# Statistics of the first row tiles redistributed between VectorE and ScalarE, w1 rounding between GpSimd and VectorE, and the convolution moved inside layer 2

### What does this kernel compute?

```python
def _quantize(W):
    gamma = jnp.mean(jnp.abs(W))
    return jnp.clip(jnp.round(W / (gamma + EPS)), -1.0, 1.0)

def _L0_ffn_ref(x, W1, b1, W2, b2):          # W1 2048x512, W2 512x2048
    h = jax.nn.relu(jnp.einsum('bsd,fd->bsf', x, _quantize(W1)) + b1)
    return jnp.einsum('bsf,df->bsd', h, _quantize(W2)) + b2

def _L0_xattn_ref(inputs, memory, conv_w, conv_b, conv_units, short_units, rate):
    conv_mem, short_mem = memory[:, :conv_units], memory[:, -short_units:]
    compression = conv(short_mem[:, :t], conv_w, window_strides=(rate,)) + conv_b
    new_short = jnp.concatenate([short_mem[:, t:], inputs], axis=1)
    new_conv = jnp.concatenate([conv_mem[:, tc:], compression], axis=1)
    return jnp.concatenate([new_conv, new_short], axis=1)

# x: 4 x 2048 x 512, ctx_1024: 4 x 77 x 512
x = x + _L0_xattn_ref(ctx_1024, _layernorm(x), conv_w, conv_b, 1024, 1024, 4)
x = x + _L0_ffn_ref(_layernorm(x), W1, b1, W2, b2)
```

### What was edited?

- The first tile of g0 is taken through both statistics, normalised and turned before the second transfer of rows is waited for; the splitting of the overflow of b1, which VectorE did there, moves into layer 1.
- ScalarE makes mean and variance of the last memory tile of g0 (Identity with a sum, Square with a sum, Copy).
- GpSimd signs two w1 chunks instead of six. Of the other fourteen it rounds eight, and VectorE rounds six (2, 3, 5, 7, 9, 11) itself before it caps them.
- The g1 memory statistics move into layer 1 of g0, chunks 7 to 11, their scales to chunk 13, and two of the additions to chunks 14 and 15.
- The convolution moves from between the layers to behind chunk 2 of layer 2. The first w2 chunks are rounded and capped somewhat earlier in the order of ScalarE and VectorE.

```diff
-W1_SIGNS = 6
+W1_SIGNS = 2
+W1_POOL = (4, 6, 8, 10, 12, 13, 14, 15)
+OVER_AT = 8
-W1_TURN_SUMS = (None, 4, 5, None)
-W1_LAST_SUMS = (6, 7, 8)
-W1_LAST_WARM = (8, 1, 0)
+W1_TURN_SUMS = (4, None, None)
+W1_LAST_SUMS = (5, 7, 6, 8)
+W1_LAST_WARM = (8, 4, 2, 1)
-W2_ROUND_AFTER = (13, 15)
+W2_ROUND_AFTER = (12, 14, 15)
+CONV_AFTER = 2
+G1_STATS_AT = 7
+G1_SCALES_AT = 13
...
+            def last_memory():
+
+                row, junk, size = chain_rows[:, T, :], sums[:, 0, 0:D], 1.0 / math.sqrt(D)
+                act.wait_ge(chain_loaded[1], DMA)
+                nc.scalar.activation(junk, row, ACT.Identity, scale=-size / D, accum_out=mean_part[:, :]).then_inc(
+                    row_summed, 1)
+                act.wait_ge(row_summed, 1)
+                nc.scalar.activation(junk, row, ACT.Square, bias=mean_part[:, :], scale=size,
+                                     accum_out=mv[:, 0, T - 1, 1:2]).then_inc(row_summed, 1)
+                nc.scalar.activation(mv[:, 0, T - 1, 0:1], mean_part[:, :], ACT.Copy, scale=-1.0 / size).then_inc(
+                    row_summed, 1)
+                act.wait_ge(row_summed, 3)
...
             root(0, 0, 1, 1)
+            root(1, 0, 1, 2)
+            last_memory()
             root(0, 1, T, T)
+            first_parts(0, ph[0])
             for j in range(4):
                 abs_sum_w1(j)
-            root(1, 0, T, 2 * T)
-            for j in range(4, 6):
+            root(1, 1, T, 2 * T - 1)
+            abs_sum_w1(4)
+            for t in range(1, T):
+                first_parts(t, ph[t])
+            for j in range(5, 7):
                 abs_sum_w1(j)
-            for t in range(T // 2):
-                first_parts(t, ph[t])
-            abs_sum_w1(6)
-            for t in range(T // 2, T):
-                first_parts(t, ph[t])
...
+                if c == G1_SCALES_AT - 1:
+                    root(0, T, 2 * T, 3 * T)
                 if c in W2_ROUND_AFTER:
                     round_w2(W2_ROUND_AFTER.index(c))
...
             def quantise_w1(c, part=slice(0, D)):
 
+                if c >= W1_SIGNS:
+                    if c in W1_POOL:
+                        dve.wait_ge(w1_pool_rounded, W1_POOL.index(c) + 1)
+                    else:
+                        dve.wait_ge(w1_loaded[[f <= c < f + n for f, n in zip(W1_FIRST, W1_PARTS)].index(True)], DMA)
+                        w1_done[0] += 1
+                        nc.vector.tensor_scalar(w1_whole[:, c, :], w1_raw[:, c, :], inv_gamma[:, 0, 1:2], 1.0, ALU.mult,
+                                                ALU.min).then_inc(w1_dve_rounded, 1)
+                        dve.wait_ge(w1_dve_rounded, w1_done[0])
+                    return nc.vector.tensor_scalar(w1_q[:, c, :], w1_whole[:, c, :], -1.0, SIGN_SIZE, ALU.max, ALU.mult)
...
-            split_over()
+            dve.wait_ge(x1_made, 1)
+            variance(1, 0, stats(1, 0, x1(0, 0)))
+            inverse_root(1, 0, 1, 2, SCALE)
+            normalise(0, 0)
             dve.wait_ge(chain_loaded[1], DMA)
-            for t in range(1, T):
+            for t in range(1, T - 1):
                 made = stats(0, t, memory(0, t))
...
-            inverse_root(0, 1, T, 2)
+            variance(0, T - 2, last)
+            inverse_root(0, 1, T, 3)
...
-            inverse_root(1, 0, T, 3, SCALE)
-            for t in range(T):
+            second_parts(0, ph[0])
+            inverse_root(1, 1, T, 4, SCALE)
+            for t in range(1, T):
                 normalise(0, t)
-            for t in range(T // 2):
+            for t in range(1, T):
                 second_parts(t, ph[t])
             for j in DVE_PARTS[0]:
                 abs_sum_w1(j)
-            for t in range(T // 2, T):
-                second_parts(t, ph[t])
...
             for c in range(CF):
+                if c >= CF - 2:
+                    more_w2(1)
                 hidden_first_rest(c)
+                if c == OVER_AT:
+                    split_over()
...
+                t = c - G1_STATS_AT
+                if 0 <= t < T:
+                    if t % TH == 0:
+                        dve.wait_ge(xs_loaded[t // TH], DMA)
+                    made = stats(0, T + t, xs[:, 1, t, :])
+                if 0 < t <= T:
+                    variance(0, T + t - 1, last)
+                last = made
+                if c == G1_SCALES_AT:
+                    rest_scales(6)
+                elif c > G1_SCALES_AT:
+                    t = c - G1_SCALES_AT - 1
+                    if t % TH == 0:
+                        for j in range(HALVES):
+                            dve.wait_ge(x_loaded[j], DMA)
+                    add_memory(1, t).then_inc(x1_made, 1)
...
+            turn(0, ph[0])
             for t in range(1, T):
                 pe.wait_ge(x1_made, t + 1)
                 warm_up(WARM_ROWS)
...
-            conv()
...
                 layer2_first(c)
+                if c == CONV_AFTER:
+                    conv()
                 if c == CF - 2:
                     sum_over()
```

More of the change, by code:

```diff
@@ L1 @@
+import math
 from contextlib import ExitStack
@@ L168, in xattn_ffn_program @@
         inv_b = sb("inv_b", [P, 2, SLOTS], F32)
+        mean_part = sb("mean_part", [P, 1], F32)
         inv_c = sb("inv_c", [P, 2, SLOTS], F32)
@@ L223, in xattn_ffn_program @@
         dve_seq = sem("dve_seq")
+        row_summed = sem("row_summed")
         eps_made = sem("eps_made")
@@ L228, in xattn_ffn_program @@
         w2_parts_added = sem("w2_parts_added")
+        w1_pool_rounded = sem("w1_pool_rounded")
+        w1_dve_rounded = sem("w1_dve_rounded")
         total_ready = sem("total_ready")
@@ L316, in _ @@
                     sp.wait_ge(total_ready, 1)
-                sp.wait_ge(w1_signs_made, (k + 1) * RATE)
+                    sp.wait_ge(w1_signs_made, W1_SIGNS)
+                by_pool = len([c for c in W1_POOL if c < (k + 1) * RATE])
+                sp.wait_ge(w1_dve_rounded, (k + 1) * RATE - W1_SIGNS - by_pool)
+                if by_pool > 0:
+                    sp.wait_ge(w1_pool_rounded, by_pool)
                 sp.dma_start(conv_wt[:, k * RATE:(k + 1) * RATE, :].rearrange("p r d -> p (r d)"), conv_w[k]).then_inc(
@@ L356, in _ @@
                                                 ALU.subtract).then_inc(w1_signs_made, 1)
[L357 to L360, removed]
+                    elif c in W1_POOL:
+                        pool.wait_ge(inv_gamma_ready[0], 1)
+                        nc.gpsimd.tensor_scalar(w1_whole[:, c, :], w1_raw[:, c, :], inv_gamma[:, 0, 1:2], 1.0, ALU.mult,
+                                                ALU.min).then_inc(w1_pool_rounded, 1)
             pool.wait_ge(over_copied, 1)
@@ L479, in _ @@
                 if c == 4:
-                    root(0, CONV, CONV + 1, 2 * T + 1)
+                    root(0, CONV, CONV + 1, 2 * T)
                 if c == CONV_TURN_AT + 1:
@@ L489, in _ @@
                 round_w2(c)
-                if c == 5:
-                    root(0, T, 2 * T, 3 * T + 1)
-                if c == 13:
-                    for t in range(T):
-                        move(0, t)
-                    root(1, T, 2 * T, 4 * T + 1)
+            root(1, T, 2 * T, 4 * T)
             for t in range(T):
                 first_rows(t)
+            for t in range(T):
+                move(0, t)
             act.wait_ge(over_summed, 1)
@@ L596, in invert_w1 @@
                     inv_gamma_ready[0], 1)
+                dve.wait_ge(inv_gamma_ready[0], 1)
             def invert_w2():
@@ L616, in abs_sum_w2 @@
                     "p c d -> p (c d)"), AX.X, ALU.add, apply_absolute_value=True).then_inc(dve_abs_summed[1], 1)
+            w1_done = [0]
             def quantise_w1(c, part=slice(0, D)):
+                if c >= W1_SIGNS:
[8 more added lines that the diff above has]
+                    return nc.vector.tensor_scalar(w1_q[:, c, :], w1_whole[:, c, :], -1.0, SIGN_SIZE, ALU.max, ALU.mult)
                 dve.wait_ge(w1_signs_made, c + 1)
-                if c >= W1_SIGNS:
-                    return nc.vector.tensor_scalar(w1_q[:, c, :], w1_whole[:, c, :], -1.0, SIGN_SIZE, ALU.max, ALU.mult)
                 sizes = w1_sizes[:, c * D:(c + 1) * D]
@@ L728, in _ @@
                 last = made
-            variance(0, T - 1, last)
-            dve.wait_ge(x1_made, 1)
-            last = stats(1, 0, x1(0, 0))
-            inverse_root(0, 1, T, 2)
+            variance(0, T - 2, last)
+            inverse_root(0, 1, T, 3)
             for t in range(1, T + 2):
@@ L738, in _ @@
                     made = stats(1, t - 1, x1(0, t - 1))
+                if t > 2:
+                    variance(1, t - 2, last)
                 if t > 1:
-                    variance(1, t - 2, last)
                     last = made
-            inverse_root(1, 0, T, 3, SCALE)
-            for t in range(T):
+            second_parts(0, ph[0])
+            inverse_root(1, 1, T, 4, SCALE)
+            for t in range(1, T):
                 normalise(0, t)
```

(17 more changed lines are left out.)

### Where does the old version spend its time?

The page is one execution under the profiler, slowest core; times in us unless marked ns, Lnnn a source line. Parts: engine busy times, 40 slices in busy tenths (PEclk is TensorE's granted clock), DMA queues, the critical chain, the costliest instruction groups (busy, mean ns, idle before and its releaser), DMA issues.

```text
span 143.0 us, 2086 instructions; the slowest of 8 cores (140.5 to 143.0 us)
## 1 busy us (share of the span) xinstructions
PE 124.9 (87%) x755; PEld 70.8 (49%) x755; DVE 106.8 (75%) x235; ACT 85.7 (60%) x151; POOL 48.3 (34%) x37
## 2 busy tenths in 40 slices
PE   1000699899999999999999999999999999999992
PEld 1000479544444543344444434444444468988881
DVE  0268989995598964989989508769999899306971
ACT  4002968089999798689246008689999796900000
POOL 5005997299999910000000003000000000099900
PEclk9999999999999999999999999999999999999999
DMA  3999999999999853000001950000000000000573
GB/s 89 263 291 294 322 319 388 307 313 334 352 336 339 318 192 131 0 0 0 0 0 25 163 110 2 0 0 5 0 0 0 0 0 5 0 0 33 184 250 125
DMA packets 9563, 19.62 MB, mean 137 GB/s; under 512 B 4785, under 2 KB 5809, under 8 KB 8658
## 3 DMA queue, kind: packets, MB, share of 16 engines
q1 hardware_dynamic: 9554, 19.50, 44.2%
HBM read 16.35 MB, written 2.10 MB: 129 GB/s over the span
## 4 chain that ended last, share of the span: by engine, by line
PE 79%; DVE 11%; DMA 7%; issue 0%; SPq 0%; ACT 0%
PE ph L947 39%; PE ph L960 10%; PE po L960 10%; PE ph L974 9%; DMA consts_chain<-chain_rest_rows 7%; PE po L974 6%; DVE bn L530 3%; PE ps L1053 2%; PE ps L974 2%; DVE xs L578 2%; DVE xt_parts L583 2%; DVE consts_chain L572 2%; PE ph L1070 1%; DVE wsum L609 1%; DVE mv L535 0%
## 5 line engine op out<-in xcount | busy, mean ns | idle before, releaser
L947 PE MATMUL ph<-xt_parts,w_q 128*128 128x512 f16 x256 | 55.9, 379 | 0.4 <-DVE w_q L624 0.4
L947 PEld LDWEIGHTS ph<-xt_parts,w_q 128*128 128x128 f16 x256 | 24.9, 98 | 30.4 <-DVE xt_parts L583 0.7
L359 POOL TENSOR_SCALAR w_q<-w_raw,inv_gamma 128x512 int16<-128x512 f32 x10 | 22.7, 2282 | 3.9 <-DVE inv_gamma L595 3.9
L915 PE MATMUL ps<-ident 128*128 128x256 f16 x49 | 8.2, 319 | 12.6 <-DVE consts_chain L572 12.5
L369 POOL TENSOR_TENSOR x_rest<-x_rest,b_all 128x512 f32<-128x512 f32 x4 | 4.9, 1270 | 37.1 <-ACT b_all L511 37.1
L635 DVE TENSOR_TENSOR h_parts<-h,h_parts 128x512 f16<-128x512 f32 x16 | 12.1, 763 | 6.5 <-ACT h L436 6.5
L960 PE MATMUL ph<-w_q,h_parts 128*128 128x512 f16 x64 | 16.4, 379 | 0.0
L960 PE MATMUL po<-w_q,h_parts 128*128 128x512 f16 x64 | 16.4, 379 | 0.0
L432 ACT ACTIVATE h_parts<-ph,b_s 128x512 f16<-128x512 f32 x16 | 11.7, 731 | 5.6 <-PE ph L947 5.6
L355 POOL TENSOR_SCALAR w_q<-w_raw 128x512 f16<-128x512 f32 x6 | 11.6, 1954 | 9.6 <-DMA w_raw<-w 9.6
L364 POOL TENSOR_TENSOR b_sum<-b_sum,conv_t 128x512 f32<-128x512 f32 x1 | 1.3, 1275 | 36.1 <-ACT conv_t L499 36.1
(11 more groups left out here) (116 smaller groups left out, 201.2 us busy)
## 6 DMA issues: line engine op xcount, KB each, us to landing
w_raw<-w SPq DMA_DIRECT2D x9, 512.0 KB, 13.4
w_raw<-conv_w SPq DMA_DIRECT2D x4, 1024.0 KB, 13.3
w_raw<-w SPq DMA_DIRECT2D x3, 1024.0 KB, 18.9
xs<-memory_rows SPq DMA_DIRECT2D x2, 512.0 KB, 20.3
x_rest<-x_rows SPq DMA_DIRECT2D x2, 512.0 KB, 22.6
out_rows<-consts_chain SPq DMA_DIRECT2D x4, 256.0 KB, 2.9
consts_chain<-chain_rest_rows SPq DMA_DIRECT2D x1, 768.0 KB, 9.8
out_rows<-x_rest SPq DMA_DIRECT2D x3, 256.0 KB, 2.7
```

The lines of the kernel that those rows point to most:

```text
L359: nc.gpsimd.tensor_scalar(w1_whole[:, c, :], w1_raw[:, c, :], inv_gamma[:, 0, 1:2], 1.0, ALU.mult, ALU.min).then_inc(w1_signs_made, 1)
L915: nc.tensor.matmul(ps[1][:, 0:2 * P], warm[:, 0:P], warm[:, :], start=True, stop=True)
L947: last = nc.tensor.matmul(z_bank(g, c)[:, :], w1_q[:, c, k * P:(k + 1) * P], part[:, k, :], start=(k == 0 and part is xt_hi), stop=(k == C ...
```

### How fast was the old version?

| | |
|---|---|
| time, three runs | 144.7 us median (144.18 to 168.74) |
| profiled execution | 145.04 us, span 143.0 us on its slowest core (140.5 to 143.0 over the cores) |
| granted TensorE clock | 1.0 on all cores (0.997 on one) |
| PE, DVE, ACT, POOL busy | 87%, 75%, 60%, 34% of the span |
| first matmul of layer 1 | 26.92 us |
| layer 1 of g0 to the start of the convolution | 26.92 to 55.24 us |
| first matmul of layer 2 of g0 | 58.82 us |
| waits of PE behind the first 20 us | 0.4 us in all |

### Did it help?

New time over old: 1.042, so slower.

The kernel after takes 150.38 us (median of four runs, 150.01 to 151.98) against 144.83 us before: ratio 1.042, 95% interval 1.032 to 1.052, so 5.55 us slower. The profiled execution took 150.67 us, with a span of 148.9 us on its slowest core (146.3 to 148.9 over the cores).

The account below looks back on a forecast made before the run. TensorE was taken to bound the kernel from layer 1's start at 26.9 us; 144.7 - 0.3 (start) + 0.2 to 0.5 (boundary pause) gave about 144.6 us, range 143.3 to 146.4, within 2% at 0.86.

Parts of the forecast that it names:

- A pause of 0 to 1 us at the boundary: Layer 1 to layer 2 of g0: w2's first cap, needed at 55.2 us, stands behind chunk 13's h part and scales; 0 to 1 us.
- The prediction's way to a slower end: VectorE's backlog delays w1 chunks and the boundary by some 3 us, about 147.8 us; slower by over 2% given 0.09.
- 0.3 us gained at the start: Before layer 1: first tile's chain fills VectorE's 1.29 us hole, overruns about 0.5 us; less work behind it; 0.3 us gained.
- The speed of the normalisations: Start, VectorE: remaining normalisations may run at 0.5 instead of 0.7 us, as where GpSimd is idle; another 0.6 us out.
- VectorE's backlog in layer 1: Layer 1 of g0: VectorE, busy 9.2 of 10 us, takes on about 10 us and falls behind; chunks finished five ahead.
- the convolution itself costs the same in both places: Between the layers or inside layer 2 of g0: the convolution costs its 3.6 us in either place.

### Why was the prediction wrong?

Predicted was no change, 144.6 us; measured was 150.38 us, 5.55 us slower than before. The prediction's own terms (144.7 - 0.3 + 0.2 to 0.5) give 144.6 to 144.9 us, of which it took the lower end; that is small against the miss.

**The main cause is the convolution's move, which uncovered a late w2 chunk.** Before, layer 1 of g0 was followed by 3.6 us of convolution, and w2's first chunk was capped in its shadow: on the slowest core layer 1 ended at 55.2 us, the cap began at 57.3 us and layer 2 at 58.8 us. With the convolution behind chunk 2 of layer 2, TensorE stood for the cap. The kernel after with the convolution alone put back took 146.05 us, so the move is worth 4.3 of the 5.55 us there, in pause and slower clock; the kernel before with the convolution alone moved took 148.59 us, 3.8 us more than before.

**"A pause of 0 to 1 us at the boundary": this step failed.** The prediction did see that the cap had to come at 55.2 instead of 57.3 us, and put it behind chunk 13's h part and 1.1 us of scales, by adding up VectorE alone; it entered the sum as 0.2 to 0.5 us. The pause was 3.3 us on every core. The prediction took chunk 13's h part from the old trace, where it began at 53.2 us; in the new one it began at 57.22 us. The missed part was a wait in ScalarE's program order: ahead of w2's first rounding and of chunk 13's activation stood the root of the g1 variances, and ScalarE idled 2.50 us for VectorE's last one at 55.06 us. VectorE then idled 1.59 us for ScalarE. With the same work, the root behind chunk 13 and the caps one place earlier, the waits at the boundary fell from 3.3 to 0.9 us and the time to 147.17 us; what either of the two edits is worth alone was not measured. The late cap is thus mostly a crossed order of two engines and only for the rest VectorE's load. The prediction's way to a slower end, VectorE's backlog delaying w1 chunks and the boundary by some 3 us for 147.8 us, had about the right size of pause, but no w1 chunk came late, and it counted neither the clock nor a loss at the start. Nor is the crossed order all there is to the pause: with the convolution alone moved in the kernel before, so with the old order and none of the added work, the pause was already 2.3 us. The change meant to cap w2 earlier, and capped it 1 us later against the end of layer 1.

**Left out of the sum: the clock.** The prediction priced a pause at its length alone. After the 3.3 us pause the granted clock fell to 0.50 (1.2 GHz) on six of eight cores, and the first three chunks of layer 2 took 6.97 instead of 5.28 us on the slowest. With the pause filled by dummy matmuls the clock stayed at 0.999 or 1.0 on all cores of the profiled execution and the chunks took 5.28 us; over four executions each, a lower mean clock (under 0.99) stood on 1 core of 32 with the fill and on 22 of 32 without. The Trainium skill's page "TensorE: Matmul & The Clock Gate" (section "What's actually happening") says that TensorE's clock has two levels only, and that an idle engine falls to 1.2 GHz. The trace agrees on six cores, with 0.50 as the lowest window; on the other two the engine stood for the same 3.3 us and kept its clock.

**"0.3 us gained at the start": this step failed too, with the wrong sign.** The prediction counted on filling a 1.29 us hole of VectorE in front of the second transfer. The hole was real, but on one core of eight, the slowest. On the others the transfer had landed by the time the first tile was through, so the new chain (statistics, root, normalisation, 2.9 us in place of a 1.0 us split on one core seen in both traces) was simply added: with the first statistic at 6.02 us in both profiles, the second transfer's statistics began at 11.77 instead of 9.80 us. What was saved behind it (one statistic, one normalisation, faster normalisations) gave back 0.6 us of the 2.0. From the first statistic to layer 1 the cores took 20.92 us in the median instead of 19.77; even against the one core with the hole, 21.07 us, next to nothing was gained. The start changed alone cost 1.65 us beside its own runs of before (146.13 against 144.48 us; 1.010, interval 1.006 to 1.015).

**The speed of the normalisations was judged rightly.** They took 0.49 us each on every core once GpSimd was idle. Before, with GpSimd at its signs, they took 0.70 us on the slowest core and 0.62 us on the others, and with the start changed alone, where GpSimd still signs six chunks, 0.58 to 0.68 us. The Trainium skill's page "SBUF — State Buffer" (section "Who interferes with whom") says that VectorE's tensor_scalar can run in a mode that shares a port pair with GpSimd, one engine blocking the other. These numbers agree with it in direction; how long one engine holds the other was not measured. The gain could not outweigh the longer chain.

**VectorE's backlog in layer 1** cost what was expected in kind and little in size: TensorE waited about 0.5 us for the sum that sets w2's threshold (from the start of layer 1 to the convolution 28.33 us before, and 28.84 us in the kernel after with the convolution put back). With the new start alone, without the six roundings and the g1 statistics on VectorE, it stayed 28.33 us. No w1 chunk came late; five chunks of lead were enough. The forecast that the convolution itself costs the same in both places held (3.64 us in each trace).

**The sum that the traces give:** 1.15 us at the start, 0.5 us in layer 1, 3.3 us of pause, and 0 to 1.7 us of clock by core, 5.0 to 6.6 us together, around the measured 5.55 us. The first two alone give about 1.7 us; the kernel with the convolution put back was 1.2 us slower than before by its median time, and 1.5 us on the median core (143.0 against 141.5 us of span). So the terms add up to within some tenths of a microsecond and not more closely.

### What carries over to other kernels?

Before a long step is moved off a boundary, look for what is made in its shadow: here 3.6 us of convolution hid a cap that was 2.3 us late. Follow the new order of every engine, not its busy share: here one root and two caps in another place, with the same work, gave back 3.2 of the 5.55 us. And a pause has to be priced with the clock behind it. Last, read a hole that a change is to fill on all cores, not only on the page's slowest one.

### What did the runs show of the hardware?

- A pause of TensorE can cost more than its length. In the profiled executions four cores of eight behind 2.3 us, and six behind 3.3 us, dropped to half clock and lost up to 1.7 us in the next 7 us; the others did not, with the same pause. Over three and four executions the mean clock was below 0.99 on 12 cores of 24 and on 22 of 32. Behind waits of 0.6 and 0.2 us it was none of 32.
- The arrival of the first transfer differs by core and run: VectorE's first statistic began between 4.3 and 6.4 us in the profile of before.
